# One PSUM bank instead of four in turn for the rank-32 product of a local-attention and FFN layer

### What does this kernel compute?

```python
# x: (16, 4096, 1024) f32; 16 heads of 64; windows of 128 tokens
q, k, v = x @ Wq + bq, x @ Wk + bk, x @ Wv + bv
# each window of queries sees its own window (causal) and the one before it
attn = softmax(mask(q_win @ k_two_win.T * 64 ** -0.5))
x = layernorm(x + (attn @ v_two_win) @ Wo + bo)
base = einsum('bsd,od->bso', x, W) + b
correction = einsum('bsr,or->bso', einsum('bsd,dr->bsr', x, V_r), C)   # r = 32
x = layernorm(x + base + correction)
```

### What was edited?

`post_XR` takes bank 0 in every window instead of bank `gi % 4`. The product, its copy by VectorE and their place in the order of the program stay as they are.

```diff
         def post_XR(gi):
             pw = gi % 2
-            bi = gi % 4
+            bi = 0
             x2fm_r = R[f"x2fm_{pw}"]
             s0res = R[f"s{bi}"]
             fns = [(lambda e, ci=ci, pw=pw, bi=bi: e.matmul(
```

### What did one profiled run look like?

The page is one execution under the profiler, slowest core; times in us unless marked ns, Lnnn a source line. Parts: engine busy times, 40 slices in busy tenths (PEclk is TensorE's granted clock), DMA queues, the critical chain, the costliest instruction groups (busy, mean ns, idle before and its releaser), DMA issues.

```text
span 2550.3 us, 37258 instructions; the slowest of 8 cores (2529.9 to 2550.3 us)
## 1 busy us (share of the span) xinstructions
PE 1780.4 (70%) x12733; PEld 915.4 (36%) x12924; DVE 612.7 (24%) x1646; ACT 1031.0 (40%) x1637; POOL 419.5 (16%) x297
## 2 busy tenths in 40 slices
PE   0118786868768677867768686777868777777865
PEld 0104443334334333434333333334433333433432
DVE  1110313132231303122140313213130312313032
ACT  2203444344444434444443534434444444444343
POOL 0010213121030212103021312102131210302112
PEclk9978797978879787887889797887979788787877
DMA  5410111102020110102011110201111010201000
GB/s 188 145 50 34 26 42 37 48 20 65 10 75 9 31 45 22 62 9 75 9 33 43 35 49 20 65 9 34 42 37 47 22 62 9 74 10 32 11 18 33
DMA packets 111295, 107.61 MB, mean 42 GB/s; under 512 B 89602, under 2 KB 89602, under 8 KB 111108
## 3 DMA queue, kind: packets, MB, share of 16 engines
q1 hardware_dynamic: 101892, 71.66, 9.5%
q0 software_dynamic: 9216, 33.56, 3.4%
HBM read 54.81 MB, written 33.55 MB: 35 GB/s over the span
## 4 chain that ended last, share of the span: by engine, by line
PE 43%; SPq 22%; ACT 12%; DVE 6%; issue 6%; DMA 6%; POOL 3%; ACTq 1%; DVEq 0%; POOLq 0%
SPq L605 22%; PE p L646 18%; PE p L667 9%; PE p L394 7%; ACT ep L730 6%; PE p L488 4%; ACT aofm L544 2%; DVE y L454 2%; ACT outb L581 2%; DMA xfm<-xb 2%; PE ps L426 1%; DVE y L514 1%; PE u L810 1%; PE u L766 1%; POOL y L441 1%
## 5 line engine op out<-in xcount | busy, mean ns | idle before, releaser
L544 ACT ACTIVATE aofm<-y 128x1024 bf16<-128x1024 f32 x128 | 135.2, 1057 | 665.4 <-DVE y L454 533.6
L394 PE MATMUL p<-wo,aofm 128*128 128x512 bf16 x960 | 324.5, 512 | 20.9 <-issue 20.9
L526 POOL DMA_DIRECT2D out<-outb x64 | 36.7, 573 | 1832.4 <-DVE x2fm L414 1703.5
L709 PE MATMUL ps<-qfm,kfm 64*128 64x128 bf16 x1792 | 172.5, 254 | 226.4 <-ACT ep L730 222.8
L646 PE MATMUL p<-xfm,wq 128*128 128x512 bf16 x1007 | 248.0, 410 | 117.2 <-DMA xfm<-xb 113.4
L730 ACT ACTIVATE ep<-ps 128x512 bf16<-128x512 f32 x496 | 296.1, 597 | 83.0 <-PE ps L709 8.4
L488 PE MATMUL p<-wt,x2fm 128*128 128x512 bf16 x961 | 270.9, 445 | 8.0 <-issue 6.1
L432 DVE CAST xr<-ps 32x128 bf16<-32x128 f32 x64 | 17.8, 279 | 1036.9 <-PE ps L426 1036.9
L667 PE MATMUL p<-wv,xfm 128*128 128x512 bf16 x1008 | 223.8, 381 | 0.8
L646 PE MATMUL p<-xfm,wk 128*128 128x512 bf16 x993 | 222.3, 380 | 1.7
L709 PEld LDWEIGHTS ps<-qfm,kfm 64*128 64x128 bf16 x1792 | 107.0, 107 | 275.0 <-issue 270.2
(11 more groups left out here) (81 smaller groups left out, 1740.8 us busy)
## 6 DMA issues: line engine op xcount, KB each, us to landing
x_sb<-x SPq DMA_DIRECT2D x16, 2048.0 KB, 7.8
out<-outb POOLq DMA_DIRECT2D x64, 512.0 KB, 2.9
xfm<-xb SPq DMA_TRANSPOSE x512, 2.3
y<-Wq SPq DMA_DIRECT2D x8, 512.0 KB, 4.4
y<-Wk SPq DMA_DIRECT2D x8, 512.0 KB, 4.2
y<-Wv SPq DMA_DIRECT2D x8, 512.0 KB, 4.6
y<-Wo SPq DMA_DIRECT2D x8, 512.0 KB, 4.4
y<-Wf SPq DMA_DIRECT2D x8, 512.0 KB, 4.0
```

The costliest lines, as they stand in the source:

```text
L394: fns = [(lambda e, ci=ci, b=bank, h=half: e.matmul(b[:], aofm[:, ci, :], wo[:, ci, h * 512:(h + 1) * 512], start=(ci == 0), stop=(ci == N ...
L544: tok = kb.emit("ac", lambda e: e.activation(aofm[:].rearrange("p c f -> p (c f)"), ybuf[:], AF.Square, accum_out=cols[:, C_VAR:C_VAR + 1] ...
L709: e.matmul(b[:, r:r + 128], ks, qs, start=True, stop=True))
```

### What were the times without the change?

| | before |
|---|---|
| median of 3 runs | 2564.1 us (2557.09 to 2567.27) |
| profiled execution, its time | 2551.91 us |
| its span on the slowest core | 2550.3 us |
| PE (TensorE matmul) busy | 1780.4 us, 70% |
| ACT (ScalarE) busy | 1031.0 us, 40% |
| DVE (VectorE) busy | 612.7 us, 24% |
| POOL (GpSimd) busy | 419.5 us, 16% |
| granted TensorE clock of the slowest core | 0.825 of full speed |

### Faster or slower?

Run time went down by 2.4%.

The kernel became faster: 2498.5 us (2494.4 to 2501.8, 8 runs) against 2560.3 us in the runs beside them (2564.1 us in the first three), a ratio of 0.9759 with a 95% interval of 0.9745 to 0.9774, or 62 us less. The profiled execution took 2497.2 us. In the two profiled executions the spans of the eight cores fell from 2543.4 to 2486.0 us on average, 57 us. In some executions the cores of one die show a lower granted clock and the time is some per cent longer; every time in this document is from the other executions.

The account below looks back on a forecast made before the run. TensorE was taken to be held by ScalarE's exponentials before the rank-32 product. Removed waits summed to 15 x (1.45 + 2.18 + 0.37) = 60 us, 57 us kept, giving 2507 us, between 2482 and 2542.

Parts of the forecast that it names:

- The sum: Removed waits before the rank-32 product over 15 supertiles: 15 x (1.45 + 2.18 + 0.37) = 60 us, 57 us kept.
- its terms for the wait itself: Before the rank-32 product: two exponentials of waiting (1.45 us) removed in the first window, three (2.18 us) in the second.
- Half of the fourth window's 0.73 us: Fourth window, beside the next supertile's transposing loads: one exponential of waiting (0.73 us) removed, only half counted, 0.37 us.
- The way to the other side: Output projection: starting earlier at the lower clock, it stretches from 5.03 towards 6.8 us, ending near 2610 us; slower 0.04.
- The rival that the higher clock (0.825 to 0.846 on the slowest core) is itself the gain: Follow-up rival, TensorE: filling the old wait with products raises the clock and gives 2500 to 2515 us; no chance stated.

### Why was the prediction right?

**The main cause is the removed wait on ScalarE's exponentials.** The prediction said that TensorE idles in front of the rank-32 product until the exponential that last read that product's bank is done, that bank 0 is free earliest, and that everything behind follows. The idle time fell from 79.7 to 13.2 us over the span, and the kernel from 2560.3 to 2498.5 us. With bank 0 kept and only the old wait put back, the wait was 80.1 us and the time 2563.4 us, that of the kernel before.

**The sum was near (60 us counted, 57 kept, 62 measured), and its terms for the wait itself were right.** Four windows of 128 tokens make a supertile, and the sum went over 15 of them: 1.45 and 2.18 us of wait were forecast for the first and second window, and 1.48 and 2.18 us were measured as means over eight cores.

**The sum assumed that these savings pass on unchanged; they did not, and the errors cancelled; that the total came out near is in part luck.** The first window became 2.45 us shorter and the second 1.00 us. The speed of the products behind the wait makes the difference, and it follows the granted clock. In one supertile's second window the output projection ran at a mean of 0.77 of full speed instead of 0.66, but the FFN product behind it at 0.66 instead of 1.00. Over the span of the slowest core the output projections took 285.0 us instead of 324.5, and the FFN products 316.3 instead of 270.9. In the first window everything behind the wait became 0.97 us shorter; its output projections had a mean clock of 0.71 before and 0.76 after on the slowest cores. With the bank changed in the first window alone the kernel gained 44 us, where the removed wait gives 22; in the second window alone it gained about 11 us on the slowest core and 23 us on the mean of the cores, where the removed wait gives 33. Why the clock moves as it does from product to product is not shown.

**Half of the fourth window's 0.73 us was counted, and the traces show nothing for it.** From the third window's start to the next supertile's q, k and v projections the kernel needs 54.7 us before and after, the time of GpSimd's additions and casts and of the transposing loads. With the fourth window alone changed that stretch took 54.8 us: the wait on the exponentials fell from 79.7 to 67.7 us, and the wait for the loads grew from 113.4 to 135.9 us. The term is 15 x 0.37 = 6 us. The time of that kernel, 2559.5 us (ratio 0.9979, 0.9959 to 1.0000), cannot tell 6 us from nothing; it is the traces that speak for nothing.

**The way to the other side did not come true.** The prediction's way to a slower kernel was that the lower clock stretches the output projection by more than the gain, from 5.03 towards 6.8 us; in the trace one product of it took 461 ns on average instead of 512.

**The rival that the higher clock (0.825 to 0.846 on the slowest core) is itself the gain fell too.** With products put into the old wait the output projection of the second window took 3.76 us instead of 4.96, but the time fell by only 0.3 to 0.9%, against 2.4%. Nor does the mean clock order the times: with bank 0 in the first three windows alone the kernel took 2490.7 us at 0.834 (mean of the cores), below the full change's 2498.5 us at 0.844, and with the fourth window alone changed the clock was 0.833 against 0.826 before, at a gain of 0 to 10 us. On the clock the Trainium skill ("TensorE: Matmul & The Clock Gate", section "What's actually happening") says that the lower clock is the default and that activity releases it. The trace agrees: with the wait filled, the projection of the second window ran at a mean of 0.91 of full speed on the slowest core, against 0.68 in the kernel before.

**Open**: without the fourth window's part the kernel measured 2490.7 us, 8 us below the full change, but the two were not run side by side. A fourth window that ends sooner lets TensorE idle longer ahead of the q, k and v projections, and their first products then run partly at the lower clock. In the kernel before, one supertile's projections after a short idle time (the row covers the first products only):

```profile
1198.34 7.93 PE L646 MATMUL p<-xfm,wq 128*128 128x512 bf16 x35 [1.60 <-DVE cols L554]
```

and in the kernel after, behind a long one:

```profile
1175.51 6.79 PE L646 MATMUL p<-xfm,wq 128*128 128x512 bf16 x22 [7.72 <-DMA xfm<-xb]
```

That is 0.23 us per product against 0.31, at a mean granted clock of 1.00 against 0.74. It fits, since the waits for the loads total 149.5 us with the full change and 93.9 us without the fourth window's part, and over all cores the time from a supertile's first projection to its first score product is 43.26 us with the full change and 42.83 us without that part, 15 x 0.43 = 6 us. But the same time differs nearly as much between the kernel before (43.34 us) and the kernel with only the old wait put back (43.01 us), which are equally fast; so no run shows that it is the 8 us.

### What carries over to other kernels?

When a small product borrows one bank of a rotation, it inherits the wait on that bank's last reader; give it the bank that comes free first, not the next in turn. Add up the removed waits only for stretches that nothing else pins: here the third and fourth of four windows last as long as a chain of loads (54.7 us), and a shorter wait there turned into a longer wait for the loads. A saved wait also shifts where TensorE's clock rises and falls, so a window's gain is to be read from its whole length, not from the wait.

### What was not expected of the hardware?

A higher clock in one stage was given back in the next. With the old wait kept but filled with products, the output projection of the second window was 1.20 us shorter, yet the window only 0.17 us. In the changed kernel, too, the mean granted clock rose in the output projections (0.68 to 0.76 in the second windows of the slowest core, 0.68 to 0.71 over all cores) and fell in the FFN products behind them (0.96 to 0.67, and 0.94 to 0.71 over all cores).
